# Zero products on TensorE ahead of the first rows, and an earlier place for two row splits on ScalarE, in a fused GNN and mixture-of-experts kernel

## The diff under test

GpSimd first writes a zero tile of 128 x 512 float16 (in the space of `late` behind the index tables). TensorE multiplies it 14 times before the first rows, 4 times between the first tile's transposes and those of the columns, and 3 times after the second tile's. On ScalarE tile 2's split stands after six of the eight parts of the second relation's weights, tile 3's stands ahead of the root weights and of tile 4's statistics, and one more hot tile stands ahead of tile 4's split. TensorE transposes tile 4 at group 13 and not 10, and VectorE splits it at group 17 and not 15.

```diff
+        idle = late[:, P + NM:P + NM + 256].bitcast(F16)
...
+            pool.memset(idle, 0.0).then_inc(s_idle, 1)
             pool.memset(mv[:, :, :], 0.0).then_inc(s_ident, 1)
...
-        LO_AT = {6: 3, 9: 10, 15: 3}
+        LO_AT = {6: 3, 9: 10, 17: 3}
...
             stats_centre(2)
-            weights_hi(1)
+            weights_hi(1, 0, 6)
             split_rows(2, 2)
+            weights_hi(1, 6, KD)
...
             stats_centre(3)
             h_out(0)
+            split_rows(3, 3)
+            h_out(1)
+            weights_hi(2)
             stats_centre(4)
-            h_out(1)
-            split_rows(3, 3)
-            weights_hi(2)
...
             h_out(2)
-            act_hots(1, 2)
+            act_hots(1, 3)
             split_rows(4, 4)
-            act_hots(2, 5)
+            act_hots(3, 5)
...
+            def keep_busy(n):
+                for _ in range(n):
+                    pe.matmul(ps[3][:, 0, :], idle[:, 0:P], idle, start=True, stop=True)
+
+            pe.wait_ge(s_idle, 1)
+            keep_busy(14)
             pe.wait_ge(s_ident, 3)
             rows_t(xn, s_n, 0, 0)
+            keep_busy(4)
             pe.wait_ge(s_col, 32)
             pe.transpose(ps[2][:, 0, 0:NCOL], col_rows[:, :], ident[0:NCOL, 0:NCOL]).then_inc(s_bt, 1)
             rows_t(xn, s_n, 1, 1)
+            keep_busy(3)
...
             for g in range(G):
-                if g in (2, 10):
-                    t = 3 + g // 10
+                if g in (2, 13):
+                    t = 3 + g // 13
                     rows_t(xn, s_n, t, t)
```

More of the change, by code:

```diff
@@ L172, in program @@
         iota_m = late[:, P:P + NM].bitcast(F16).rearrange("p (k c) -> p k c", c=2)
+        idle = late[:, P + NM:P + NM + 256].bitcast(F16)
+        assert P + NM + 256 <= D
         b2_raw = late[0:KB, :]
@@ L285, in program @@
         s_ident = sem("s_ident")
+        s_idle = sem("s_idle")
         s_const = sem("s_const")
```

## What the kernel has to compute

```python
def rgcn_conv(x, edge_index, edge_type, W_rel, W_root, bias):      # W_*: 1024 x 286
    src, dst = (edge_index[0], edge_index[1])
    h_src = x[src]
    out = x @ W_root + bias
    for r in range(2):
        w = (edge_type == r).astype(x.dtype)
        msg = h_src @ W_rel[r] * w[:, None]
        sums = segment_sum(msg, dst, num_segments=N)
        cnt = segment_sum(w, dst, num_segments=N)
        out = out + sums / maximum(cnt, 1.0)[:, None]
    return out

def gnn(h):
    norm_x = t5_layer_norm(h, ln_weight)
    return h + elu(rgcn_conv(norm_x, ...)) @ wo_weight

x = x + gnn(layernorm(x))
x = x + ffn(layernorm(x))    # 2 shared experts + top 2 of 8 experts, 1024 -> 256 -> 1024, gelu
```

## The kernel as it stood

| | before |
|---|---|
| median of 3 runs | 339.84 us |
| lowest and highest | 338.38, 341.04 us |
| profiled execution | 341.86 us |
| its span in the trace | 340.1 us |

### One profiled run, no edit

The page is one execution under the profiler, slowest core; times in us unless marked ns, Lnnn a source line. Parts: engine busy times, 40 slices in busy tenths (PEclk is TensorE's granted clock), DMA queues, the critical chain, the costliest instruction groups (busy, mean ns, idle before and its releaser), DMA issues.

```text
span 340.1 us, 5809 instructions
## 1 busy us (share of the span) xinstructions
PE 319.3 (94%) x1904; PEld 277.5 (82%) x1904; DVE 226.7 (67%) x436; ACT 165.2 (49%) x269; POOL 72.8 (21%) x93
## 2 busy tenths in 40 slices
PE   0999799998999999989998999999999999999994
PEld 0899798787889888869997888887888888868873
DVE  3987799986658456852755668556466656581994
ACT  2979969994121313342248485545645545520000
POOL 6650410001010110110031234222123410004840
PEclk9999999999999999999999999999999999999998
DMA  8960013000001136397043394699889981224994
GB/s 251 350 167 1 2 44 125 2 3 14 2 0 63 64 96 202 136 309 302 3 135 113 125 308 187 226 366 331 284 279 308 377 357 71 106 81 172 312 342 156
DMA packets 26752, 57.58 MB, mean 169 GB/s; under 512 B 2701, under 2 KB 16281, under 8 KB 26724
## 3 DMA queue, kind: packets, MB, share of 16 engines
q1 hardware_dynamic: 20198, 33.89, 29.4%
q0 software_dynamic: 3888, 14.16, 12.6%
q10 hardware_dynamic: 2638, 9.17, 6.9%
HBM read 66.25 MB, written 14.03 MB: 236 GB/s over the span
## 4 chain that ended last, share of the span: by engine, by line
PE 73%; DVE 9%; ACT 6%; issue 5%; DVEq 3%; DMA 1%; POOL 0%; ACTq 0%
PE ps L1397 38%; PE ps L1666 16%; PE ps L1512 5%; PE ps L1656 4%; PE ps L1407 3%; DVEq L1056 2%; DVE work L1042 2%; DVE big L1053 1%; PE ps L1547 1%; PE ps L1475 1%; DMA y_acc<-in_x 1%; PE ps L1674 1%; ACT arena_r L842 1%; PE ps L1422 1%; DVE st L981 1%
## 5 line engine op out<-in xcount | busy, mean ns | idle before, releaser
L1397 PE MATMUL ps<-arena_r 128*128 128x512 f32 (+1 forms) x264 | 67.4, 401 | 0.2 <-DVE arena_r L1127 0.2
L1666 PE MATMUL ps<-big,tile 128*128 x272 | 61.8, 380 | 1.6 <-ACT tile L903 1.0
L1397 PE MATMUL ps<-arena_r,xt 128*128 128x286 f32 (+1 forms) x360 | 60.8, 313 | 0.0
L1397 PE MATMUL ps<-xt,arena_r 128*128 128x314 f32 (+2 forms) x312 | 59.7, 343 | 0.2 <-DVE xt L1118 0.2
L1666 PEld LDWEIGHTS ps<-big,tile 128*128 128x128 f32 x272 | 51.4, 190 | 9.8 <-issue 2.3
L1397 PEld LDWEIGHTS ps<-arena_r 128*128 128x128 f32 (+1 forms) x264 | 47.9, 188 | 11.0 <-DVE arena_r L1127 0.6
L1397 PEld LDWEIGHTS ps<-xt,arena_r 128*128 128x128 f32 (+1 forms) x312 | 50.2, 187 | 6.4 <-DVE xt L1118 0.4
L633 POOL DMA_INDIRECT big<-xrow,tok_i x17 | 31.7, 1867 | 100.0 <-PE ps L1656 75.7
L1397 PEld LDWEIGHTS ps<-arena_r,xt 128*128 128x128 f32 (+1 forms) x360 | 51.5, 196 | 0.2
L933 ACT ACTIVATE arena_r<-raw 128x2048 fp32r x17 | 32.5, 1910 | 27.1 <-DMA raw<-in_L_ffn_W 17.3
L1326 DVE TENSOR_TENSOR arena_r<-raw,arena_r 128x2048 fp32r<-128x2048 f32 x17 | 38.8, 2284 | 2.3 <-ACT arena_r L933 2.2
(11 more groups left out here) (221 smaller groups left out, 376.0 us busy)
## 6 DMA issues: line engine op xcount, KB each, us to landing
big<-in_L_ffn_W SPq DMA_DIRECT2D x19, 1024.0 KB, 7.8
raw<-in_L_ffn_W SPq DMA_DIRECT2D x19, 1024.0 KB, 9.9
yrow<-work ACTq DMA_DIRECT2D x17, 512.0 KB, 3.0
raw<-in_L_gnn_W_rel SPq DMA_DIRECT2D x2, 1144.0 KB, 10.7
y_acc<-in_x SPq DMA_DIRECT2D x4, 512.0 KB, 8.2
xrow<-work SPq DMA_DIRECT2D x4, 512.0 KB, 2.9
raw<-in_L_ffn_sW SPq DMA_DIRECT2D x2, 1024.0 KB, 6.0
sw_raw<-in_L_ffn_sW SPq DMA_DIRECT2D x2, 1024.0 KB, 12.5
```

What stands on the lines that cost most here:

```text
L1397: ins = pe.matmul(out_ap, a, b, start=start and k == 0, stop=stop and k == n - 1)
L1666: ins = pe.matmul(ps[1][:, i % 2, 0:HID], xg_t[:, k * P:(k + 1) * P], big[:, bass.ds(ring * UNIT + k * HID, HID)], start=k == 0, stop=k == ...
```

## Expected

VectorE was taken to set the pace until about 81 us; gains of about 4.1 us, less about 0.65 us for tile 4, net 3.4 us: 339.84 - 3.4 = 336.4 us, range 335.0 to 339.3.

## Measured

Faster: a run takes 0.87% less time than it did.

The changed kernel takes 337.28 us (median of 10 runs, 336.45 to 337.76) against 340.37 us before (10 runs, 338.38 to 341.37). The ratio is 0.9913, with a 95% interval of 0.9893 to 0.9933: 3.1 us or 0.9% faster. The runs also lie closer together: they span 1.3 us, where those of before span 3.0 us.

What follows compares the result with a forecast made beforehand.

Steps and rivals of the forecast that it cites:

- That VectorE's loop sets the end of this part, and that what follows moves with it: Until about 81 us VectorE's counting loop sets the pace; the 3.4 us net gain at its end carries through.
- That the zeros lift the rate before the first rows and hold it: TensorE's start: zeros from about 1 us lift the rate before 7.93; tile 2's transposes end near 21.4, not 25.2.
- The small pads between the transposes: TensorE's early transposes: the pads of 4 and 3, about 0.2 us each product, fit into gaps.
- That one trace stood for the kernel before: TensorE's cold start: eight transposes in 1.94 us, 48 projection products in 9.14 us, taken as the kernel's usual times.
- the earlier start of the loop (1.45 us): Tile 2's split after six weight parts on ScalarE: VectorE's loop starts near 26.0 instead of 27.44, 1.45 us.
- That the first count product comes early enough to remove waits of 1.27 and 0.17 us: VectorE's counting loop: the first count comes near 29 us, removing the 1.27 us wait and a following 0.17.
- That tile 3's split ahead of tile 4's statistics removes most of a 1.62 us wait: VectorE's counting loop: most of the 1.62 us wait for tile 3's split goes, 0.4 us kept back.
- That tile 4's later place gives 0.65 us back: VectorE's counting loop: tile 4's split, moved to group 17, makes VectorE wait about 0.65 us.
- The way to the other side: Zeros fail to raise or hold the rate; tile 2's split comes 3 us late: 341.5 us, no separate chance given.

Runs made afterwards that it cites:

- the first trace of the kernel before: The kernel before, unedited, in its first traced run, with TensorE's rate rising near 20.8 us: 341.86 us.
- the second trace of before: The kernel before, no edit, traced again on another chip than that of the four experiments: 339.68 us.

## Looking back

### Why the prediction was right in direction and size, and where its steps missed

The main cause of the 3.1 us: VectorE's counting loop, which the first aggregation waits for, is starved less. TensorE runs its first products at the full rate, so tile 2 comes sooner, and ScalarE splits tile 3 ahead of tile 4's statistics, so tile 3 does. Measured from ScalarE's start on the second relation's weights to the first aggregation, the first trace of the kernel before takes 61.3 us and the changed kernel 57.6, 3.7 less; VectorE's waits in this stretch add up to 5.17 us and to 1.49, also 3.7 less. In all eight traces (three of the kernel before, one of the changed kernel, four with a part of the change taken out) the stretch less these waits is 55.9 to 56.5 us. With the zero products alone the stretch is 59.3, with the new order alone 60.2. So against a trace of before with a late rate the zeros bring 2.0 us alone, the order about 1 (0.4 us of its 1.1 comes from an earlier rise of the rate in that trace), and with the rate up the order is worth 1.7. One of the three traces of before had the full rate early by itself, and a stretch of 59.3, so against an average run of before the zeros bring less than 2.0. In the times the parts alone are less sure: the zeros alone took 339.6 us and the order alone 340.08, against 340.58 for the kernel before, and both intervals reach no gain at all.

**That VectorE's loop sets the end of this part, and that what follows moves with it.** It held. In all eight traces the aggregation starts after 0.65 us of idle time, released by the same VectorE memset, and the part behind it stays between 258.4 and 259.4 us.

**That the zeros lift the rate before the first rows and hold it.** It held in the three traces that have all 21 of them (the changed kernel, the zeros alone, and the change with tile 2's split put back). The first 48 projection products took 6.89 us and not 9.14, the first eight transposes 1.06 and not 1.94. The small pads between the transposes (4 and 3 zero products), which the forecast took only as a cost that fits into gaps, are needed: without them a trace shows the granted clock fall to 0.50 (1.2 GHz) from 12.7 to 19.5 us, the 48 products take 9.37 us, and the kernel takes 339.33 us, with runs from 336.44 to 342.18. In seven of these ten runs the mean granted clock is 0.990 or less, as in the traced one (0.988), and they have a median of 339.85 us; in the ten runs of the changed kernel it is never under 0.996. The zeros and pads cost nothing that reaches the aggregation: the kernel before, in a run in which the rate rose by itself at 12 us, and the kernel with the zeros alone have the same stretch, 59.30 and 59.31 us.

**That one trace stood for the kernel before.** This step failed. The forecast took the late rise of the rate (about 20.8 us) as a property of the kernel. Traced again, the same kernel had it near 12 us in one run and near 19.6 in another, and the first 48 products took 6.96 and 8.73 us. The profiled run of before took 341.86 us, 1.5 above the median of 340.37. So the traces differ by 3.9 us at the aggregation, and the medians by 3.1. That the forecast gain of 3.4 us came out near 3.1 is in part luck: the sum was too small against its own trace, which showed 3.9, and that trace was slower than the median. The forecast time of 336.4 us is 0.9 below the measured 337.28, and 0.5 of this is its starting value, 339.84 us from three runs. The chances put faster by over 1% a little ahead (0.49) of within 1% (0.44); the measured 0.9% is the second. The Trainium skill, page "TensorE: Matmul & The Clock Gate", section "What's actually happening", says that the number of slow products at the start differs between runs of one kernel; the three traces of before agree, with 9.14, 8.73 and 6.96 us.

**That the earlier start of the loop (1.45 us) comes from tile 2's split among the weight parts.** The size was near, 1.78 us measured (27.44 to 25.66); the cause was wrong. With tile 2's split put back behind all eight parts the kernel takes 337.79 us, and the stretch is 57.59 us against 57.58. The early transposes of tile 2, which end at 21.10 us and not 25.21 (the forecast had 21.4), do it. The split between the parts costs VectorE a wait of 0.55 us, and without early transposes 3.00 us.

**That the first count product comes early enough to remove waits of 1.27 and 0.17 us.** Most of it came: one wait of 0.28 us is left, so 1.16 us are gone and not 1.44.

**That tile 3's split ahead of tile 4's statistics removes most of a 1.62 us wait.** It held: the forecast was 1.62 less 0.4 us, and the wait fell from 1.62 to 0.23, by 1.39. It is worth more than this beside the zeros: with the zeros alone this wait is 2.34 us, since VectorE comes earlier and ScalarE waits behind tile 4's statistics as before. It takes both parts of the change to bring tile 3's low part from 36.51 to 32.18 us.

**That tile 4's later place gives 0.65 us back.** It gave back 0.43 us, the wait before its low part. Together 1.78, 1.16 and 1.39 less 0.43 are the 3.9 us by which the two traces differ.

**The way to the other side**, zeros that do not raise or hold the rate at 341.5 us, did not come. The run without the pads shows that a fall of the clock was a real risk, but not a loss against before: its trace has 1 us more in the stretch than the changed kernel (58.62 against 57.58), and its median is 2.1 us above the changed kernel's (339.33 against 337.28) and still 1.3 below the 340.58 of the kernel before.

### What to carry to other kernels

TensorE can be started ahead of its data with products of zeros, at no cost where it idles anyway, but the light stretches behind need filling too (337.28 us with the pads, 339.33 without), and the gain reaches the end only where the engine it feeds is free to take the work: look for what stands ahead of the next hand-over on the engine between. Where runs of a kernel differ by a per cent, trace it more than once before building a sum on one trace. Count stretches from a common event only where what follows waits for that event; adding up the waits of the engine that sets the pace needs no such event.

### What the runs showed of the hardware

- The same kernel had TensorE's full rate from about 12 us on in one run and from about 20 us on in two others (20.8 and 19.6). The granted clock showed 1.00 in all these stretches, while eight transposes took 1.94 us and later ones 1.04. Ahead of the aggregation only the trace without the pads, where the clock fell after it had been up, shows 0.50. At the start of this kernel the durations tell the rate (0.24 us from one projection product to the next, and 0.13 later), and the recorded clock does not.
- The 14 zero products of 512 columns took 4.82 to 5.58 us in four traces. Four of them took 1.03 us when the rate was up.
- Transposes run at the full rate once it is up (1.06 us for eight), and in the second trace of before it rose while TensorE did little else than transposes (1.70 us for eight, then 1.50 for twelve small ones, where the first trace has 1.97 and 2.73). In the other two traces it rose only among the projection products. The Trainium skill, page "TensorE: Matmul & The Clock Gate", section "Part 4: PE-mode transpose", says that the full clock does not engage for transposes; these rows differ, and the measurement decides.
